# A two-layer kernel: no empty products at the start, logarithmic divisors and a second output bank in the mix, paired scores in the attention

## The edit

- Start: the 14 products that TensorE runs on the identity ahead of its first transposes go. VectorE no longer inverts `dt`, and ScalarE forms one exponential fewer, as the factors now multiply.
- Divisors: 1 / (norm + eps) is formed by ScalarE as ln, exp, ln, exp on 128x128 elements for each tile; before it was a square root on ScalarE, then an addition with a multiplication and a reciprocal on VectorE. A multiplication stays on VectorE. The function tables are loaded in other places.
- Mix: one scaling of 128x1024 for two units in place of two of 128x512; three product buffers in place of two; outputs of the two halves alternate between two banks, from which VectorE reads directly, without ScalarE's copy. The sums of squares of one unit pair now come behind the first scaling.
- Attention: TensorE issues the scores of the long and the short tile together; the projections of k and q are issued two pairs ahead in place of one; k and the values have banks of their own; the order on ScalarE and VectorE follows, and most of the output projection of the short tile moves ahead of the last turns.

```diff
-def divisors(dve, m, rn, t, done, before):
+def divisors(dve, m, rn, t, done):
 
     own = slice(4 * t, 4 * t + 4)
     w = m["W"][:, HG * t:HG * (t + 1)].rearrange("p (g u) a -> p g (u a)", u=2)
-    dve.scalar_tensor_tensor(out=rn, in0=m["nr"][:, own], scalar=NORM_EPS, in1=w, op0=ALU.add, op1=ALU.mult).then_inc(done, 1)
-    dve.wait_ge(done, before + 1)
-    dve.reciprocal(rn, rn).then_inc(done, 1)
+    dve.tensor_tensor(rn, m["nr"][:, own], w, ALU.mult).then_inc(done, 1)
+
+
+def over_norms(act, m, t, done):
+
+    v, squares = m["nr"][:, 4 * t:4 * t + 4], m["ss"][:, 4 * t:4 * t + 4]
+    act.activation(v, squares, ACT.Ln, bias=m["guard"][:, 0:1]).then_inc(done, 1)
+    act.wait_ge(done, 4 * t + 1)
+    act.activation(v, v, ACT.Exp, scale=0.5).then_inc(done, 1)
+    act.wait_ge(done, 4 * t + 2)
+    act.activation(v, v, ACT.Ln, bias=m["guard"][:, 1:2]).then_inc(done, 1)
+    act.wait_ge(done, 4 * t + 3)
+    act.activation(v, v, ACT.Exp, scale=-1.0).then_inc(done, 1)
...
-        dve.reciprocal(rdt[:], dt[:]).then_inc(s["rdt"], 1)
...
-        for _ in range(FIRST_WARM):
-            pe.matmul(GATE[1][:, 0:P], k.ident[:], k.ident[:])
...
-            act.activation(m["nr"][:, 4 * t:4 * t + 4], m["ss"][:, 4 * t:4 * t + 4], ACT.Sqrt).then_inc(s["root"], 1)
+            over_norms(act, m, t, s["root"])
...
-        act.activation(exi[:], CUM[:, 0:P], ACT.Exp, scale=-1.0).then_inc(s["exF"], 1)
...
-        act.preload_act_table_set("sqrt_and_others")
+        act.wait_ge(s["guards"], 2)
         for g in range(2 * TILES - 1, UNITS // 2 - AHEAD - 1):
             keep(act, g)
             square(act, g)
@@ -578,8 +584,8 @@
                 act.wait_ge(s["skip_loaded"], 32)
                 for f in range(2):
                     act.mul(m["own"][:, f], k.ident[:], skip[:, f:f + 1])
-            if g in (9, 11):
-                root((g - 9) // 2)
+            if g in (8, 11):
+                root((g - 8) // 3)
...
-        pool.wait_ge(s["exF"], 4)
-        pool.wait_ge(s["rdt"], 1)
-        pool.tensor_tensor(factor[:, :, 0], rdt[:], exi[:], ALU.mult).then_inc(s["factors"], 1)
-        pool.tensor_copy(factor[:, :, 1], rdt[:]).then_inc(s["factors"], 1)
+        pool.wait_ge(s["exF"], 3)
+        pool.wait_ge(s["ab"], 1)
+        pool.tensor_copy(factor[:, :, 0], ab[:, 0]).then_inc(s["factors"], 1)
+        pool.tensor_copy(factor[:, :, 1], dt[:]).then_inc(s["factors"], 1)
         pool.memset(factor[:, :, 2], 1.0).then_inc(s["factors"], 1)
-        pool.tensor_copy(factor[:, :, 3], ex[:, 1]).then_inc(s["factors"], 1)
+        pool.tensor_copy(factor[:, :, 3], ex[:, 2]).then_inc(s["factors"], 1)
...
-    RB, RC, RQ = 4, 4, 6
+    RB, RC, RP, RQ = 4, 4, 3, 6
...
-    TP, OWN, SCALED, SC, YG, HO = k.bank[0], k.bank[1], k.bank[2:4], k.bank[6:8], k.bank[4], k.bank[5]
+    TP, OWN, SCALED, SC, YG = k.bank[0], k.bank[1], k.banks[:, 2:4], k.bank[6:8], k.bank[4:6]
+    SPREAD, TURNED, OUT = YG[1][:, 0:LINKS * P], [bank[:, 2 * P:3 * P] for bank in YG], YG[1][:, 3 * P:4 * P]
...
             t, f, j = split(q)
+            bank = YG[f]
             pe.wait_ge(s["masked"], q // 2 + 1)
             if j == 0:
+                n = links(t, f)
                 pe.wait_ge(s["uz"], 2 * t + 2)
-                if q == 0:
+                if n == 0:
                     pe.wait_ge(fs["bc"], PAIRS)
-                if q > 0:
-                    pe.wait_ge(s["ygc"], q // 4)
+                elif n == 1:
+                    pe.wait_ge(fs["ent"], 2)
+                else:
+                    pe.wait_ge(s["gs"], n - 1)
+                    pe.wait_ge(s["yg_done"], n - 1)
+                    if f == 1:
+                        pe.wait_ge(s["oc"], t)
                 if t > 0:
                     pe.wait_ge(s["hz"], 2 * (links(t - 1, f) + 1))
...
         def turn_state(t, f):
             pe.wait_ge(s["hT"], links(t, f) + 1)
-
-            if links(t, f) > 0:
-                pe.wait_ge(s["hz"], 2 * links(t, f))
-            else:
-                pe.wait_ge(fs["ent"], 2)
-            if t > 0:
-                pe.wait_ge(s["oc"], t)
-            pe.transpose(HO[:, 0:P], hT[:, f].rearrange("p a n -> p (a n)"), k.ident[:]).then_inc(s["turned"], 1)
+            pe.wait_ge(s["yg_done"], links(t, f) + 1)
+            pe.transpose(TURNED[f], hT[:, f].rearrange("p a n -> p (a n)"), k.ident[:]).then_inc(s["turned"], 1)
 
         def project_out(t):
             pe.wait_ge(s["yg_done"], 2 * t + 2)
             if t == 0:
                 pe.wait_ge(fs["o_loaded"], 16)
-            if t >= LINKS:
-                pe.wait_ge(s["hz"], 2 * 2 * LINKS)
+            if t > 0:
                 pe.wait_ge(s["oc"], t)
             for f in range(2):
-                mm = pe.matmul(HO[:, P:2 * P], yg[:, t % 2, f], m["w_out"][:, f], start=(f == 0), stop=(f == 1))
+                mm = pe.matmul(OUT, yg[:, t % 2, f], m["w_out"][:, f], start=(f == 0), stop=(f == 1))
...
-        def take(n):
-            act.wait_ge(s["yg"], 4 * n + 4)
-            if n >= 2:
-                act.wait_ge(s["yg_done"], n - 1)
-                t, f = divmod(n - 2, 2)
-                if t < LINKS:
-                    act.wait_ge(s["gs"], links(t, f) + 1)
-            act.copy(ygc[:, n % 2], YG[:, 0:2 * N + P]).then_inc(s["ygc"], 1)
...
-                act.activation(m["nr"][:, 4 * t:4 * t + 4], m["ss"][:, 4 * t:4 * t + 4], ACT.Sqrt).then_inc(fs["root"], 1)
+                over_norms(act, m, t, fs["root"])
+            if p == 8:
+                act.preload_act_table_set("sqrt_and_others")
...
-        def scale(q):
-            g, u = divmod(q, 2)
-            dve.wait_ge(fs["rn"], 2 * (g // 4) + 2)
+        def scale(g):
+            dve.wait_ge(fs["rn"], g // 4 + 1)
             dve.wait_ge(fs["weighed"], g + 1)
-            if q >= 2:
-                dve.wait_ge(s["prod"], q - 1)
-            own = rn[:, g // 4 % 2, g % 4, u * 4 * G4:(u + 1) * 4 * G4]
-            dve.tensor_tensor(SCALED[u][:].rearrange("p (a n) -> p a n", n=N), m["bc"][:, q].rearrange("p (a n) -> p a n", n=N),
-                              own.unsqueeze(2).broadcast_to([P, 4 * G4, N]), ALU.mult).then_inc(s["scaled"], 1)
+            if g >= 1:
+                dve.wait_ge(s["prod"], 2 * g)
+            own = rn[:, g // 4 % 2, g % 4]
+            dve.tensor_tensor(SCALED.rearrange("p u (a n) -> p (u a) n", n=N),
+                              m["bc"][:, 2 * g:2 * g + 2].rearrange("p u (a n) -> p (u a) n", n=N),
+                              own.unsqueeze(2).broadcast_to([P, 2 * 4 * G4, N]), ALU.mult).then_inc(s["scaled"], 1)
 
         def products(q):
             n = q // 2
             if q % 2 == 0:
                 dve.wait_ge(loaded[slot_of(n)], 16 * (n // RL + 1 + (n % RL == 0)))
-            dve.wait_ge(s["scaled"], q + 1)
-            if q == 0:
-
-                dve.wait_ge(fs["weighed"], 2 * HG // 2)
-            if q >= 2:
-                dve.wait_ge(s["bt"], q - 1)
-                dve.wait_ge(s["ct"], q - 1)
-            sc = SCALED[q % 2][:].rearrange("p (i b k n) -> p i b k n", b=2, k=2, n=N)
-            dve.tensor_tensor(pp[:, q % 2].rearrange("p (i b k c n) -> p i b k c n", b=2, k=2, c=2, n=N),
+            dve.wait_ge(s["scaled"], n + 1)
+            if q < RP:
+
+                dve.wait_ge(fs["weighed"], HG // 2 * (q + 1))
+            else:
+                dve.wait_ge(s["bt"], q - RP + 1)
+                dve.wait_ge(s["ct"], q - RP + 1)
+            sc = SCALED[:, q % 2].rearrange("p (i b k n) -> p i b k n", b=2, k=2, n=N)
+            dve.tensor_tensor(pp[:, q % RP].rearrange("p (i b k c n) -> p i b k c n", b=2, k=2, c=2, n=N),
                               sc.unsqueeze(4).broadcast_to([P, G4, 2, 2, 2, N]), two_by_two(rec, slot_of(n), q % 2),
                               ALU.mult).then_inc(s["prod"], 1)
 
         def state(t, f):
             n = links(t, f)
-            dve.wait_ge(s["ygc"], 2 * t + f + 1)
+            dve.wait_ge(s["yg"], 4 * n + 4)
             if n == 0:
                 dve.wait_ge(fs["ent"], 2)
             if t > 0:
                 dve.wait_ge(s["hT"], links(t - 1, f) + 1)
-                dve.tensor_tensor(gs[:, f], ygc[:, f, 0:2 * N], hT[:, f, 0], ALU.add).then_inc(s["gs"], 1)
+                dve.tensor_tensor(gs[:, f], YG[f][:, 0:2 * N], hT[:, f, 0], ALU.add).then_inc(s["gs"], 1)
             else:
-                dve.tensor_copy(gs[:, f], ygc[:, f, 0:2 * N]).then_inc(s["gs"], 1)
+                dve.tensor_copy(gs[:, f], YG[f][:, 0:2 * N]).then_inc(s["gs"], 1)
...
-            dve.tensor_tensor(yg[:, t % 2, f], ygc[:, f, 2 * N:], m["gateT"][:, f, tok], ALU.mult).then_inc(s["yg_done"], 1)
+            dve.tensor_tensor(yg[:, t % 2, f], YG[f][:, 2 * N:2 * N + P], m["gateT"][:, f, tok], ALU.mult).then_inc(s["yg_done"], 1)
...
         dve.wait_ge(fs["factors"], 4)
-        sums(SUMMED)
         divide(0)
         scale(0)
-        scale(1)
+        sums(SUMMED)
         sums(SUMMED + 1)
         sums(SUMMED + 2)
...
-                scale(q + 1)
```

(161 more changed lines are left out.)

20 lines of the change are left out of this document (8 added, 12 removed).

## What the kernel has to compute

```python
# x [4, 512, 128]; every block is x = x + block(layernorm(x))
# L0 attention: H = 32 heads, N = 32 states, DH = 8
proj  = x @ W_in.T;  gate, value_raw, params = split(proj)
value = silu(causal_conv4(value_raw) + dw_bias)
dt = clip(softplus(params[..., 0] + dt_bias), 1e-4, 0.1);  kd = 0.5 * sigmoid(params[..., 1]);  A = exp(A_log)
bc = (value @ W_bc.T).reshape(B, T, H, 4, N)
bc = bc / (sqrt(sum(bc * bc, -1)) + 1e-8);  Bz, Bx, Cz, Cx = bc
for each token:                       # u = value by heads
    S = 1 / (1 + dt * k + dt * dt * A)
    z = S * (z - dt * A * s + dt * (Bz x u))
    s = s + dt * z + dt * (Bx x u)
    y = Cz . z + Cx . s
out = ((y + skip * value) * silu(gate)) @ W_out.T
# L0 ffn: silu(w1 x) * (w2 x), gelu(h1 .), gelu(h2 .), w3
# L1 attention: rmsnorm; 16 heads of 64, causal softmax, sigmoid gate of each head, Wout
# L1 ffn: as L0 ffn
```

## The kernel as it stood

| | |
|---|---|
| time, median of 3 | 307.36 us (306.93 to 307.42) |
| profiled execution, slowest core (core 0) | 321.4 us, granted clock 0.897 |
| the same, core 3 | 304.7 us, granted clock 1.000 |
| busy on the slowest core | PE 299.9, DVE 213.8, ACT 174.9, POOL 152.5 us |
| chain that ended last | PE 39%, POOL 10%, DVE 6%, issue 5% |

### Profiler output for the unedited kernel

How to read it: one execution, slowest core, us unless ns; L and a number is a source line. 1 busy time by engine, 2 the same in 40 slices (tenths; PEclk the granted TensorE clock), 3 DMA queues, 4 the chain that set the end, 5 groups by cost and what they waited for, 6 DMA issues and landing times.

```text
span 321.4 us, 5615 instructions; the slowest of 8 cores (303.7 to 321.4 us)
## 1 busy us (share of the span) xinstructions
PE 299.9 (93%) x1853; PEld 189.1 (59%) x1853; DVE 213.8 (67%) x674; ACT 174.9 (54%) x351; POOL 152.5 (47%) x217
## 2 busy tenths in 40 slices
PE   7789999999999979989799999999998999999994
PEld 7443333334444556667577768889644655577883
DVE  3599987979677969999989442202558877864200
ACT  2685555667656595555345653624756566643421
POOL 1393666557973568897897730000005345350000
PEclk9968888888888888888668999999999999999999
DMA  3792321404866747468997003900000000000000
GB/s 78 227 314 117 149 97 70 197 33 146 286 173 184 195 107 191 111 186 210 315 261 243 4 2 75 310 3 2 1 0 0 2 0 2 0 4 0 2 0 16
DMA packets 27187, 34.64 MB, mean 108 GB/s; under 512 B 2581, under 2 KB 22549, under 8 KB 25621
## 3 DMA queue, kind: packets, MB, share of 16 engines
q1 hardware_dynamic: 26886, 34.15, 35.1%
q10 hardware_dynamic: 272, 0.13, 0.1%
HBM read 25.68 MB, written 8.60 MB: 107 GB/s over the span
## 4 chain that ended last, share of the span: by engine, by line
PE 39%; POOL 10%; DVE 6%; issue 5%; ACT 1%; POOLq 0%; DVEq 0%; ACTq 0%
PE banks L1252 13%; PE banks L1454 4%; POOL det L1082 4%; PE banks L1226 3%; PE banks L1438 3%; PE banks L1428 2%; PE banks L763 2%; PE banks L1278 2%; POOL early L1083 2%; POOL early L1063 2%; POOL wide L1083 2%; PE banks L1401 2%; DVE banks L1630 2%; PE banks L728 1%; PE banks L1460 1%
## 5 line engine op out<-in xcount | busy, mean ns | idle before, releaser
L248 PE MATMUL banks<-wide,valueT 128*128 128x512 f32 x128 | 72.0, 714 | 0.0
L1737 POOL TENSOR_SCALAR pr<-pr,rs,sg 128x512 f32<-128x512 f32 (+1 forms) x32 | 21.0, 667 | 72.3 <-DVE rs L1645 72.3
L248 PEld LDWEIGHTS banks<-wide,valueT 128*128 128x128 f32 x128 | 27.9, 225 | 39.8 <-issue 39.8
L972 DVE TENSOR_TENSOR det<-banks,ring 128x1024 f32<-128x1024 f32 x32 | 38.5, 1217 | 7.0 <-POOL wide L1083 5.2
L636 POOL TENSOR_TENSOR spare<-spare 128x512 f32<-128x512 f32 (+3 forms) x40 | 27.4, 686 | 22.6 <-ACT spare L268 20.2
L394 DVE SCALAR_TENSOR_TENSOR banks<-ring,beta,banks 128x64 f32<-128x64 f32 x128 | 35.6, 278 | 0.0
L852 ACT COPY early<-banks 128x512 f32<-128x512 f32 x32 | 18.8, 589 | 30.3 <-PE banks L731 30.3
L391 DVE TENSOR_TENSOR banks<-banks,bc 128x64 f32<-128x64 f32 x128 | 28.9, 226 | 6.2 <-ACT ring L238 6.0
L1082 POOL TENSOR_TENSOR det<-det 128x256 f32<-128x256 f32 x32 | 23.4, 732 | 13.2 <-DVE det L972 10.2
L1252 PE MATMUL banks<-bc 128*128 128x256 f32 x128 | 28.6, 380 | 0.0
L397 DVE TENSOR_TENSOR ring<-ring,banks 128x64 f32<-128x64 f32 x128 | 27.3, 213 | 0.0
(11 more groups left out here) (226 smaller groups left out, 576.2 us busy)
## 6 DMA issues: line engine op xcount, KB each, us to landing
ring<-psi SPq DMA_DIRECT2D x15, 768.0 KB, 7.7
psi<-ring SPq DMA_DIRECT2D x7, 1024.0 KB, 3.9
wide<-in_w_bc SPq DMA_DIRECT2D x4, 1024.0 KB, 12.0
bc<-in_f_h SPq DMA_DIRECT2D x2, 1024.0 KB, 11.5
wide<-in_f_h SPq DMA_DIRECT2D x2, 1024.0 KB, 9.9
psi<-ring SPq DMA_DIRECT2D x2, 512.0 KB, 3.5
bc<-in_wkv SPq DMA_DIRECT2D x1, 1024.0 KB, 10.2
bc<-in_f_w SPq DMA_DIRECT2D x3, 256.0 KB, 7.0
```

The source lines that it names most:

```text
L248: mm = pe.matmul(k.bank[6 - g % 2 * 2 + u][:], m["valueT"][:, c, t * P:(t + 1) * P], w_bc[:, c, o:o + 4 * HN], start=(c == 0), stop=(c == 1))
L972: dve.tensor_tensor(pp[:, q % 2].rearrange("p (i b k c n) -> p i b k c n", b=2, k=2, c=2, n=N), sc.unsqueeze(4).broadcast_to([P, G4, 2, 2, ...
L1737: pool.tensor_scalar(row, row, rs[:, g % 2, sl, h:h + 1], sg[:, sl, hd:hd + 1], ALU.mult, ALU.mult).then_inc(s["scaled"], 1)
```

## Forecast, written ahead of the run

VectorE and GpSimd were taken to pace the mix, with TensorE nearly full in the attention. Minus 5 (mix), plus 0.3 (start) and minus 1.7 (attention) gave about minus 6.4 us: 301.0 us, range 297.5 to 305.5.

## On the chip

New time over old: 1.0038, so close to no change.

The change makes the kernel slower: 309.13 us (median of 20 runs, 308.12 to 309.69) against 307.72 us, a ratio of 1.0038 with a 95% interval of 1.0024 to 1.0052. Forecast were 301.0 us and a range of 297.5 to 305.5 us. In some executions the cores of a die run at a lower granted clock and end some per cent later; these are left out of the ratios, and as the kernel before ran so every time on one of the chips used further down (322.37 us), kernels that ran there are compared with each other alone.

A forecast was written before the change was run, and what follows sets the result against it.

The forecast's parts named there:

- The sum of the prediction: Whole kernel: minus 5 us mix, plus 0.3 us start, minus 1.7 us attention, about minus 6.4 us.
- the clock at the start: Start: without the empty products TensorE meets its first projections colder, plus 1.2 us on the way to the scan.
- off the path: Mix: ScalarE's logarithms and exponentials replace the square root and output copies without lying on the path; no cost given.
- forecast minus 5 us: Mix: of GpSimd's 10.4 us of waiting, the ceiling, 5 us are expected to be won.
- The scalings: Mix, VectorE: 16 wide scalings at about 1.2 us replace 32, 19.5 us against 20.4 us, about 1 us less.
- The 3.9 us of reciprocals: Mix, VectorE: four reciprocals go, 3.9 us less work on an engine that paces the kernel.
- the third buffer: Mix: lets GpSimd ride over VectorE's other work, within the 5 us expected from its 10.4 us of waiting.
- forecast plus 0.3 us: Start: minus 0.9 us for a reciprocal ahead of the scan, plus 1.2 us for colder projections.
- forecast minus 1.7 us: Attention: scores in pairs and projections two ahead take about 1.7 us of TensorE's 3.4 us idle time.
- idle time of TensorE in three windows: Attention: TensorE busy 13.24, 14.39 and 14.00 of 15 us; 3.4 us idle is nearly all better order can give.
- The strongest way to the other side: Rival: half-speed start delays front some 3 us, GpSimd paces mix, paired scores queue on VectorE; about 309.0 us; slower 0.08.

## Afterwards

### Why the prediction was wrong

**The main cause.** On cores at full clock the change is a small gain and not one of 6.4 us: 1.2 us between two cores that both began the scan at 18.4 us (304.7 to 303.5 us), and about 0.7 us once the start of the eight cores is averaged. TensorE's clock takes more than that away on the cores that set the time. Over the 20 runs after the change, the 52 cores with a mean granted clock of 0.99 or more ended at 304.3 us on average and the 67 with less than 0.98 at 306.6 us. With 34 products on the identity in TensorE's idle spells and, but for a wait moved with them, nothing else altered, the kernel went from 309.44 to 307.49 us on one chip (307.20 us over comparable runs), no core had a half-clock stretch between 30 and 300 us, and the eight cores of the profiled execution ended within 1.2 us of each other instead of 4.0 us. The sum of the prediction held no term for the clock behind idle spells; it spoke of the clock at the start alone.

The clock is what made a small gain a loss, but it is the smaller part of the 8.1 us between the forecast (301.0 us) and the result (309.13 us). Roughly 2 us are the clock, as far as the 34 products give them back. About 5.6 us are gains that did not come: 2.5 us in the mix, 1.5 us ahead of it and 1.6 us in the attention, each taken up below. The other 0.4 us are the kernel before itself, 307.72 us where the forecast started from 307.36 us.

**How it comes about.** The step that failed is that ScalarE's logarithms and exponentials would lie "off the path". The traces show them on it three times: near 85 us (1.5 us, under "The start"), near 103 us (here) and near 134 us (under "The mix"). In the second step of the mix they stand on ScalarE ahead of a copy out of PSUM, the memory that TensorE writes its results to, and TensorE waits for that copy. Timeline of core 4 after:

```profile
102.75 0.41 ACT L162 ACTIVATE nr<-ss,guard 128x128 f32<-128x128 f32 x1
103.20 0.31 ACT L164 ACTIVATE nr<-nr 128x128 f32<-128x128 f32 x1
103.54 0.40 ACT L166 ACTIVATE nr<-nr,guard 128x128 f32<-128x128 f32 x1
...
103.97 0.31 ACT L168 ACTIVATE nr<-nr 128x128 f32<-128x128 f32 x1
104.19 0.57 ACT L860 COPY early<-banks 128x512 f32<-128x512 f32 x1
...
104.90 0.66 PE L736 MATMUL banks<-ident,early 128*128 128x128 f32 x2 [2.50 <-ACT early L860]
```

Four dependent instructions, 1.5 us, where one square root took 0.33 us. TensorE idles 2.50 us, where before the change core 3 idled 1.30 us:

```profile
102.44 0.41 PE L728 MATMUL banks<-ident,det 128*128 128x128 f32 x2 [1.30 <-POOL det L1082]
```

From 104 to 110 us core 4 was granted 0.64 and then 0.50, that is 1.2 of 2.4 GHz. The two later falls of this core stood behind idle spells too:

```profile
143.07 0.41 PE L736 MATMUL banks<-ident,early 128*128 128x128 f32 x2 [1.58 <-POOL early L1079]
...
233.42 0.70 PE L1411 MATMUL banks<-xq,bc 128*128 128x256 f32 x2 [2.02 <-ACT v L1566]
```

Core 3, which fell near 106 us alone, took 1.6 us longer over the products (72.0 instead of 70.4 us); the four cores with a second fall near 146 us took 1.6 to 2.9 us longer, and core 4, with a third, also 1.6 us longer in the attention. The Trainium skill says in "TensorE: Matmul & The Clock Gate", section "Loop structure matters more than you think", that the loop nest decides whether matmuls stay warm. The trace agrees as far as the falls in the middle of this kernel stood behind idle spells and none came where the spells were filled; but all eight cores had the 2.50 us wait, and three of them kept 1.00. In "ScalarE: Activation LUTs", section "Rules for kernel authors", the Trainium skill gives about 0.3 us for an activation with its bias from a `[128,1]` operand plus 0.83 ns for an element, an estimate of 0.41 us for 128 elements. The two logarithms, which have such a bias, took 0.41 and 0.40 us, the two exponentials 0.31 us.

With the divisors put back on VectorE the half clock near 106 us was gone from all eight cores; with the old attention the one near 234 us was gone too. Near 145 us both those kernels still had it: that idle spell is not new, as the kernel before shows one of 1.67 us at the same step, near 139 us, behind which one core fell. The ratios of the two to the kernel before were 0.9998 and 0.9994, where the kernel with the 34 products, beside them on the same chip, stood at 0.9952 (0.9921 to 0.9983).

**The mix: forecast minus 5 us, measured minus 2.5 us.** The scalings fell by 0.8 us, as forecast. The 3.9 us of reciprocals went, but hardly anything of them was won: the four multiplications left on VectorE grew from 2.2 to 3.8 us, and at the third tile VectorE waits 2.16 us for the last of ScalarE's four instructions, where before the change it waited for nothing:

```profile
134.38 1.93 DVE L156 TENSOR_TENSOR banks<-nr,W 128x128 f32<-128x128 f32 x1 [2.16 <-ACT nr L168]
```

The growth and the wait together make 3.8 us. What did fall are VectorE's instructions that take the outputs, now read from their bank without ScalarE's copy: the gated outputs from 4.6 to 2.0 us, the first step of the states from 2.2 to 0.9 us. The other step that failed is that the third buffer would give GpSimd's waits back: they went from 10.3 to 9.2 us, and with two buffers in the kernel with the 34 products the time was 307.45 instead of 307.49 us. At the start of the feed-forward the third buffer was worth about 0.8 us there. With three buffers the wait comes in four pieces. The longest, 3.6 us ahead of GpSimd's first combination (1.6 us before the change), is as long with two buffers and stands behind the late first product; the next longest, 2.7 us, stands behind VectorE's wait of 2.16 us. At full clock the last product started 70.4 us behind the first instead of 73.3 us, and the feed-forward 80.8 instead of 83.3 us: a gain of 2.5 us.

**The start: forecast plus 0.3 us.** Up to the scan this held: it began 0.4 us later (18.4 instead of 17.95 us, means of eight cores), and with the empty products put back it started 1.0 us sooner (17.3 instead of 18.4 us). But the first product then came 1.5 us later, 70.7 us behind the scan's start instead of 69.2 us. By the trace of core 7, ScalarE's divisors (84.37 to 85.87 us) held up its copy of the next projection, and VectorE waited 2.21 us for the squares behind it:

```profile
87.93 1.22 DVE L1006 TENSOR_REDUCE ss<-spare 128x32 f32<-128x1024 f32 x1 [2.21 <-ACT spare L278]
```

With the divisors put back as before, 0.9 to 1.0 us of the 1.5 us returned on two cores, compared with the kernel with the 34 products on the same chip. The prediction had no such term.

**The attention: forecast minus 1.7 us, measured minus 0.1 us.** The steady step from one pair of heads to the next did shrink, from 6.42 to 5.90 us, and the time from the first scores to the last values from 57.7 to 56.2 us. But the projections of the second pair, 1.4 us, now stand ahead of the first scores (48.4 us behind the start of the feed-forward instead of 47.0 us). The step that failed is that idle time of TensorE in three windows can be taken out without putting work ahead of the first scores. With the old attention put back, the scores started 47.0 us behind the feed-forward again and the stretch from first scores to last values took 57.8 us again.

At full clock the parts behind the scan's start add up: plus 1.5, minus 2.5, minus 0.1 make minus 1.1 us, of 1.2 us measured between the two cores. The strongest way to the other side had named the cold start and a mix without gain; the half clock in the middle it had not.

### What to carry to other kernels

An engine with spare time is not off the path: look at which instruction of it another engine awaits next, and put a chain of small dependent instructions behind that one, not ahead of it. The slowest of eight cores sets the time, so compare the cores of one execution: if the same program ends 4 us apart, read the granted clock in windows and look for the wait ahead of each fall. A single core compared with a single core can mislead as well: the scan began up to 1.4 us apart on cores of one execution. When TensorE must wait for a few microseconds between dense stages, products that nobody needs can be worth their energy: 34 in the middle made a ratio of 0.9952 to the kernel before, 14 at the start alone 1.0005.

### What the runs showed of the hardware

TensorE's granted clock fell to 0.50 behind idle spells of only 1.6 to 2.5 us, and not on every core: cores 0, 6 and 7 had the same 2.50 us wait near 103 us as the others and kept 1.00. With the divisors put back one core even fell near 126 us, behind waits of 0.84, 0.94 and 0.43 us between short bursts. Before the change too one of four cores that ran near full clock fell, behind 1.67 us. On one chip all cores, with any of the four kernels, also had a granted clock of 0.81 in parts of 68 to 111 us; its cause was not looked for and stays open. What decides between cores with the same wait stays open as well.
